# A selective scan's skip term moved from GpSimd to TensorE, and one input term in twelve from VectorE to GpSimd

## The edit

TensorE makes the skip term: x_main times a diagonal matrix of D, accumulated in PSUM as the first product of a batch. ScalarE makes the two diagonals once, ahead of softplus. GpSimd makes the input term where N % 12 == 5 (11 states of 128), from u and a row of B that a DMA spreads over the partitions, into a tile in SBUF; VectorE made these before. The spreading matrix `sel` is replaced by a column of the identity, broadcast. Three loops ahead of the scan, on ScalarE, VectorE and TensorE, are unrolled.

```diff
+        POOL_EVERY, POOL_FIRST = 12, 5
+        def on_pool(N):
+            return N % POOL_EVERY == POOL_FIRST
         def on_dve(N):
-            return N % 3 == 2
+            return N % 3 == 2 and not on_pool(N)
...
+            def row_for_pool(N):
+                b, n_ = N // NS, N % NS
+                at_least(sp, sc["pown"], pool_terms(N))
+                sp.dma_start(b_row[:, :], bc_d[n_:n_ + 1, b * L:(b + 1) * L].to_broadcast([P, L])).then_inc(row_in, 16)
...
-                at_least(sp, sc["hc"], item(2 * G - 7))
+                at_least(sp, sc["hc"], 2 * G - 6)
                 src = bc_d[NS + n_:NS + n_ + 2, b * L:(b + 1) * L]
                 sp.dma_start(cs[G % 4], src.unsqueeze(0).to_broadcast([P, 2, L])).then_inc(cs_in[G % 4], 16)
+                if on_pool(2 * G + POOL_FIRST):
+                    row_for_pool(2 * G + POOL_FIRST)
...
-            def skip_term(b):
-                M = b * ITEMS
-                at_least(pool, sc["ns"], M - 2)
-                for g in range(NG):
-                    last = nc.gpsimd.tensor_scalar(hc[M % 3][:, g, :], xm[:, g, b * L:(b + 1) * L], Dp[:, g:g + 1], None,
-                                                   ALU.mult)
-                last.then_inc(sc["hc"], 1)
+            def own_input(N):
+                b, k = N // NS, pool_terms(N)
+                pool.wait_ge(row_in, 16 * (k + 1))
+                pool.wait_ge(sc["u"], b + 1)
+                if k:
+                    pool.wait_ge(sc["scan"], N - POOL_EVERY + 1)
+                nc.gpsimd.tensor_tensor(term[:, :, :], u[b % 2], b_row[:, :].unsqueeze(1).to_broadcast([P, NG, L]),
+                                        ALU.mult).then_inc(sc["pown"], 1)
...
             for b in range(NB):
-                skip_term(b)
                 for n_ in range(NS):
                     output_term(b * NS + n_)
+                    if b * NS + n_ + 4 < NM and on_pool(b * NS + n_ + 4):
+                        own_input(b * NS + n_ + 4)
                     if n_ == 3 and b + 1 < NB:
                         input_product(b + 1)
...
+            for g in range(NG):
+                link(nc.scalar.activation(diag_D[:, g * P:(g + 1) * P], ident[:, :], ACT.Copy, scale=Dp[:, g:g + 1]))
...
             def scan(N):
-                if on_dve(N):
+                source = term[:, :, :] if on_pool(N) else ps[N % 2][:, :, :]
+                if on_pool(N):
+                    dve.wait_ge(sc["pown"], pool_terms(N) + 1)
+                elif on_dve(N):
...
-                at_least(dve, sc["hc"], item(N - 3))
+                at_least(dve, sc["hc"], N - 2)
...
+            def skip_terms(b):
+
+                at_least(pe, sc["y"], b)
+                for q in range(TPB):
+                    for g in range(NG):
+                        nc.tensor.matmul(ps[2][:, q // 2, (q % 2) * DI + g * P:(q % 2) * DI + (g + 1) * P],
+                                         xm[:, g, b * L + q * P:b * L + (q + 1) * P], diag_D[:, g * P:(g + 1) * P],
+                                         start=q % 2 == 0 and g == 0, stop=False, skip_group_check=True)
...
                 if N >= 2:
-                    M = item(N - 2) - 1
-                    if M % ITEMS == 1:
-                        output_sum(M - 1)
-                    output_sum(M)
+                    if (N - 2) % NS == 0:
+                        skip_terms((N - 2) // NS)
+                    output_sum(N - 2)
```

More of the change, by code:

```diff
@@ L110, in mamba_moe_attention_moe_kernel @@
             arena = early.enter_context(nc.sbuf_tensor("arena", [P, 40, L], f32))
-            sel = early.enter_context(nc.sbuf_tensor("sel", [NS, NS, P], f32))
+            b_row = early.enter_context(nc.sbuf_tensor("b_row", [P, L], f32))
+            term = early.enter_context(nc.sbuf_tensor("term", [P, NG, L], f32))
         ring = arena[:, 16:36, :]
@@ L194, in mamba_moe_attention_moe_kernel @@
         ZERO, IDENT, MASKED, TABLES = range(1, 5)
-        carried = sem("carried")
         made_pe, made_act = sem("made_pe"), sem("made_act")
@@ L213, in mamba_moe_attention_moe_kernel @@
         ln = [sems(f"ln{k}", "mom root " * (k > 1) + "num " * (k > 0) + "norm tr xT") for k in range(4)]
-        pre = sems("pre", "wk wk_hi wk_lo x_lo conv xm xp dtr split dtp absd soft dsum dt")
+        pre = sems("pre", "wk wk_hi wk_lo x_lo conv xm xp dtr split dtp soft dt")
         bc_sent = [sem(f"bc_sent{k}") for k in range(2)]
@@ L217, in mamba_moe_attention_moe_kernel @@
         cs_in = [sem(f"cs_in{k}") for k in range(4)]
-        sc = sems("sc", "u bt btc ut utc da dbt dbx bb own scan hc ns y")
+        row_in = sem("row_in")
+        sc = sems("sc", "u bt btc ut utc da dbt dbx bb own pown scan hc ns y")
         po = sems("po", "z sz gated tr gc o add")
@@ L249, in mamba_moe_attention_moe_kernel, with pool_terms @@
         NM = NB * NS
+        POOL_EVERY, POOL_FIRST = 12, 5
+        def on_pool(N):
+            return N % POOL_EVERY == POOL_FIRST
         def on_dve(N):
-            return N % 3 == 2
+            return N % 3 == 2 and not on_pool(N)
+        def pool_terms(N):
+            return sum(on_pool(m) for m in range(N))
         def dve_terms(N):
-            return N // 3
+            return sum(on_dve(m) for m in range(N))
         def act_terms(N):
[L258 to L263, removed]
+            return N - dve_terms(N) - pool_terms(N)
+        diag_D = Wk[:, 0, :]
         smalls = []
@@ L295, in barrier, with fours @@
             eng.wait_ge(phase_done, ended(n))
[L297 to L315, removed]
+        def fours(one):
+            for b in range(NB):
+                one(b, b % 4)
         def thrice_unrolled(first, second, third):
@@ L387, in turn @@
             return before + i // slots
-        def carry(eng):
-            eng.sem_inc(carried, 1)
         sz, gy = [[ring[:, r + 2 * j:r + 2 * j + 2, :] for j in range(2)] for r in (0, 4)]
@@ L585, in _ @@
                     .then_inc(pre["x_lo"], 1)
-            link(nc.gpsimd.memset(sel[:, :, :], 0.0))
-            link(nc.gpsimd.affine_select(out=sel[:, :, :], in_=sel[:, :, :], compare_op=ALU.not_equal, fill=1.0,
-                                         base=0, pattern=[[-1, NS], [0, P]], channel_multiplier=1))
             link(nc.gpsimd.memset(eps[:, :], LN_EPS))
@@ L612, in input_product @@
                 nc.gpsimd.tensor_tensor(u[b % 2], dt[:, :, w], xm[:, :, w], ALU.mult).then_inc(sc["u"], 1)
-            def skip_term(b):
-                M = b * ITEMS
-                at_least(pool, sc["ns"], M - 2)
-                for g in range(NG):
-                    last = nc.gpsimd.tensor_scalar(hc[M % 3][:, g, :], xm[:, g, b * L:(b + 1) * L], Dp[:, g:g + 1], None,
-                                                   ALU.mult)
-                last.then_inc(sc["hc"], 1)
+            def own_input(N):
[6 more added lines that the diff above has]
+                                        ALU.mult).then_inc(sc["pown"], 1)
             def output_term(N):
-                M = item(N) - 1
                 pool.wait_ge(cs_in[N // 2 % 4], 16 * (N // 8 + 1))
-                at_least(pool, sc["ns"], M - 2)
+                at_least(pool, sc["ns"], N - 2)
                 pool.wait_ge(sc["scan"], N + 1)
                 row = cs[N // 2 % 4][:, N % 2, :]
-                nc.gpsimd.tensor_tensor(hc[M % 3], h[N % 3], row.unsqueeze(1).to_broadcast([P, NG, L]), ALU.mult)\
+                nc.gpsimd.tensor_tensor(hc[N % 3], h[N % 3], row.unsqueeze(1).to_broadcast([P, NG, L]), ALU.mult)\
                     .then_inc(sc["hc"], 1)
@@ L741, in one @@
                     act.wait_ge(s["tr"], b + 1 + 2)
-                    carry(act)
                     dst = xT[:, bass.ds(b, 1), PAD:].rearrange("p o t -> p (o t)")
@@ L787, in copy_dt @@
                 act.wait_ge(pre["xp"], b + 1)
-                carry(act)
                 nc.scalar.activation(dtr[0:RANK, bass.ds(b, 1), :].rearrange("p o t -> p (o t)"), ps[3][R0:R1, j, :],
                                      ACT.Copy).then_inc(pre["dtr"], 1)
-            thrice_skewed(act, evacuate(0, TRB, lnw, lnb), silu_conv, copy_dt)
+            thrice_unrolled(evacuate(0, TRB, lnw, lnb), silu_conv, copy_dt)
             nc.scalar.preload_act_table_set("natural_log_exp_and_others")
@@ L805, in softplus @@
                     last = nc.scalar.activation(a[:, g, :], ps[j][:, g, :], ACT.Abs, bias=dtb[:, g:g + 1])
[L806 to L809, removed]
+                link(last)
+                link(nc.scalar.activation(a, a, ACT.Exp, scale=-1.0))
                 nc.scalar.activation(own, a, ACT.Ln, bias=1.0)\
                     .then_inc(pre["soft"], 1)
-            fours(act, softplus)
+            fours(softplus)
             barrier(act, 3)
@@ L846, in _ @@
             for N in range(NM):
-                if not on_dve(N):
+                if not on_dve(N) and not on_pool(N):
                     input_term(N)
@@ L1256, in soft_dt @@
```

(37 more changed lines are left out.)

## The computation

```python
x_main = jax.nn.silu(jnp.swapaxes(x_conv, 1, 2))
A = -jnp.exp(A_log)
x_dbl = x_main @ x_proj_w
dt, B_ssm, C_ssm = jnp.split(x_dbl, [DT_RANK, DT_RANK + D_STATE], axis=-1)
dt = jax.nn.softplus(dt @ dt_proj_w + dt_proj_b)
dA = jnp.exp(A[None, None] * dt[..., None])
dBx = dt[..., None] * B_ssm[:, :, None, :] * x_main[..., None]
def scan_fn(h, inp):
    dA_t, dBx_t, C_t = inp
    h = dA_t * h + dBx_t
    y_t = jnp.einsum('bdn,bn->bd', h, C_t)
    return (h, y_t)
...
y = y + x_main * D_param[None, None, :]
```

## Where the time went without the edit

| | before |
|---|---|
| time, median of 3 runs | 1147.38 us (1147.31 to 1149.69) |
| the profiled execution | 1149.59 us, span 1147.6 us |
| TensorE busy (page) | 905.3 us, 79% |
| VectorE busy | 838.4 us, 73% |
| ScalarE busy | 771.6 us, 67% |
| GpSimd busy | 711.6 us, 62% |
| all 128 scans | 284.9 us, 2271 ns each |
| all 128 output terms | 298.9 us, 2361 ns each |

### Profiler output for the unedited kernel

The page is one execution under the profiler, slowest core; times in us unless marked ns, Lnnn a source line. Parts: engine busy times, 40 slices in busy tenths (PEclk is TensorE's granted clock), DMA queues, the critical chain, the costliest instruction groups (busy, mean ns, idle before and its releaser), DMA issues.

```text
span 1147.6 us, 16155 instructions
## 1 busy us (share of the span) xinstructions
PE 905.3 (79%) x4818; PEld 688.0 (60%) x4818; DVE 838.4 (73%) x1474; ACT 771.6 (67%) x1554; POOL 711.6 (62%) x536
## 2 busy tenths in 40 slices
PE   1999577877777777777756999995778766999982
PEld 0764266656666565666654777773555645777771
DVE  6424598999999999954756777765577657887856
ACT  1347678888888788843333888884656634888866
POOL 0120288998998989960677545427765555377760
PEclk9997588999999999967966999997887867999995
DMA  4000476766677668610112477722211114465416
GB/s 113 5 7 7 133 193 199 225 174 183 219 211 191 176 197 237 183 26 1 42 52 87 113 200 205 201 66 64 52 36 38 36 40 120 124 171 156 130 33 204
DMA packets 127879, 139.20 MB, mean 121 GB/s; under 512 B 16054, under 2 KB 86181, under 8 KB 127796
## 3 DMA queue, kind: packets, MB, share of 16 engines
q1 hardware_dynamic: 117892, 121.15, 37.8%
q0 software_dynamic: 9088, 16.94, 4.7%
q10 hardware_dynamic: 816, 0.11, 0.1%
HBM read 76.86 MB, written 63.11 MB: 122 GB/s over the span
## 4 chain that ended last, share of the span: by engine, by line
PE 50%; DVE 17%; ACT 15%; POOL 8%; issue 7%; DMA 2%; DVEq 0%; SPq 0%; POOLq 0%; ACTq 0%; PEldq 0%
PE ps L1656 9%; PE ps L1657 8%; PE ps L1658 8%; DVE arena L1281 7%; POOL arena L628 5%; PE ps L1744 3%; PE ps L1714 3%; PE ps L1929 2%; ACT arena L841 2%; ACT arena L831 2%; PE ps L1888 2%; ACT arena L830 2%; PE ps L1752 2%; PE ps L2002 1%; PE ps L1808 1%
## 5 line engine op out<-in xcount | busy, mean ns | idle before, releaser
L628 POOL TENSOR_TENSOR arena<-arena 128x1024 f32<-128x1024 f32 x128 | 298.9, 2361 | 36.0 <-DVE arena L1281 32.3
L1281 DVE TENSOR_TENSOR_SCAN arena<-arena,ps 128x1024 f32<-128x1024 f32 x128 | 284.9, 2271 | 20.7 <-PE ps L1744 12.9
L653 POOL DMA_INDIRECT xs<-hx,slot x128 | 127.7, 998 | 100.6 <-DVE slot L1359 63.9
L1714 PE MATMUL ps<-ident,arena 128*128 128x128 f32 x1088 | 149.5, 289 | 17.2 <-POOL arena L628 14.3
L1714 PEld LDWEIGHTS ps<-ident,arena 128*128 128x128 f32 x1088 | 131.7, 149 | 24.9 <-POOL arena L628 20.9
L1744 PE MATMUL ps<-ident,arena 128*128 128x128 f32 x688 | 102.5, 297 | 55.7 <-DVE arena L1281 41.2
L841 ACT ACTIVATE arena<-arena,bT 128x256 f32<-128x256 f32 x344 | 145.4, 494 | 0.0
L1744 PEld LDWEIGHTS ps<-ident,arena 128*128 128x128 f32 x688 | 81.3, 151 | 98.5 <-ACT arena L841 80.3
L676 POOL DMA_INDIRECT yd<-yb,dest x92 | 94.5, 1027 | 53.9 <-ACT yb L948 32.0
L830 ACT ACTIVATE arena<-softplus_dt,Aneg 128x512 f32<-128x512 f32 x128 | 91.7, 716 | 41.7 <-DVE arena L1281 41.7
L1496 DVE TENSOR_TENSOR h_lo<-hs,h_hi 128x512 fp32r<-128x512 f32 x90 | 71.6, 809 | 43.3 <-ACT h_hi L927 43.2
(11 more groups left out here) (284 smaller groups left out, 2159.6 us busy)
## 6 DMA issues: line engine op xcount, KB each, us to landing
xs<-zero SPq DMA_DIRECT2D x16, 2340.0 KB, 11.3
arena<-bc_rows SPq DMA_DIRECT2D x64, 512.0 KB, 5.4
x_blk<-xs SPq DMA_DIRECT2D x52, 260.0 KB, 3.0
w_raw<-in_L_ffn_w SPq DMA_DIRECT2D x58, 128.0 KB
ys<-yb SPq DMA_DIRECT2D x29, 256.0 KB, 2.6
big<-yd SPq DMA_DIRECT2D x8, 512.0 KB, 4.8
w_raw<-in_L_ffn_Wg SPq DMA_DIRECT2D x23, 128.0 KB
w_raw<-in_L_ffn_Wu SPq DMA_DIRECT2D x23, 128.0 KB
```

The costliest lines, as they stand in the source:

```text
L628: nc.gpsimd.tensor_tensor(hc[M % 3], h[N % 3], row.unsqueeze(1).to_broadcast([P, NG, L]), ALU.mult)\
L653: pool.indirect_dma_start(out=xs, out_offset=bass.IndirectOffsetOnAxis(ap=slot[:, q, t:t + 1], axis=0), in_=hx[:, t, :], in_offset=None).t ...
L1281: nc.vector.tensor_tensor_scan(h[N % 3].rearrange("p g t -> p (g t)"), dA[N % 2].rearrange("p g t -> p (g t)"), ps[N % 2][:, :, :].rearran ...
L1714: return nc.tensor.matmul(out_, in_, ident[:, :], is_transpose=True, start=first_, stop=False, skip_group_check=True)
```

## Forecast, written ahead of the run

VectorE and GpSimd, stalling on each other, were taken to bound the scan stage, GpSimd setting a 43.4 us floor per batch. 6.4 us less over the batches, 0.5 us given back ahead: 1141.5 us, 8 times in 10 between 1134 and 1148.

## On the chip

Run time went up by 1.9%.

| | before | after |
|---|---|---|
| time, median of 10 runs each | 1147.08 us (1144.84 to 1149.69) | 1168.43 us (1163.03 to 1174.45) |
| ratio to before | | 1.0189, 95% interval 1.0164 to 1.0214 |
| span of the profiled execution | 1147.6 us | 1163.9 us |
| VectorE's last sum copy of the scan stage starts | 507.97 us | 526.44 us |
| from there to the end | 639.6 us | 637.5 us |

The change made the kernel 21 us slower; the forecast was 1141.5 us. The last two rows of the table place it: the scan stage ends 18.5 us later, and what follows is no longer than it was. These two rows are of one execution each, whose spans differ by 16.3 us where the medians differ by 21.4. The scan stage of the kernel before runs from 128 to 508 us of its span, about 380 us, and not 360.

A forecast was written before the change was run, and what follows sets the result against it.

The forecast's parts named there:

- The skip products and the added products cancel on GpSimd: Scan stage: GpSimd loses 16 skip products (25.0 us), gains 11 input terms (26.0 us), plus 1.0 us in all.
- balanced pair: Scan stage: VectorE (84.63 of 90 us busy) and GpSimd (83.65) hand three buffers to and fro, each stalling on the other's bursts.
- VectorE's 13.5 us come through by half, 6.4 us: Scan stage: VectorE loses 11 products, 13.5 us; half comes through, a batch at about 44.7 us, 6.4 us less.
- TensorE's skip matmuls are even: Scan stage: TensorE takes the skip as 64 real matmuls and drops 11 spreads; taken as even.
- The row for GpSimd is not waited for: Scan stage: GpSimd's row is requested about eight states ahead, some 22 us, so it should not be waited for.
- The unrolled loops bring nothing: Ahead of the scan: the unrolled loops were put at nothing.
- The stage lies at 128 to 492 us: The change was said to act in the scan stage, placed at about 128 to 492 us.
- The strongest way to the other side: Scan stage: GpSimd can't catch up, VectorE waits for buffers, skip matmuls delay input terms; 0.4 us more per batch, 1151 us.

## Review

### Why the prediction was wrong

It placed the time at 1141.5 us; it was 1168.43. The main cause is the work that the change puts on GpSimd. Its 11 added products cost about 15 us by their time alone, and about as much again because they leave their result in SBUF, where the scan that reads it and GpSimd's own products exclude each other. The chain of kernels, each one step from the next, in ratios to the kernel before, with the start of VectorE's last sum copy in the trace of each:

| kernel | ratio | step | last sum copy |
|---|---|---|---|
| before | 1 | | 507.97 us |
| skip term moved to TensorE, `sel` replaced and the loops unrolled | 0.9996 | -0.04% | 507.34 us |
| and 11 products off VectorE, made as 0.22 us stubs on GpSimd, scans reading PSUM | 0.9919 | -0.77% (8.8 us) | 495.67 us |
| and the 11 products in full on GpSimd, scans still reading PSUM | 1.0052 | +1.33% (15.3 us) | 517.61 us |
| and the scans reading them in SBUF: the change | 1.0189 | +1.37% (15.7 us) | 526.44 us |

The intervals of these ratios are 0.0018 to 0.0032 either way, so each of the last three steps is clear of them, but its size is known to 3.5 to 4.6 us only. The traces, one execution each, divide the loss otherwise: 21.9 us for the time of the products and 8.8 us for the contention. The sum of the two is 31 us by either measure.

- *The skip products and the added products cancel on GpSimd, 25.0 against 26.0 us.* This is the step that failed. They are equal in busy time and not in worth. Without its skip products, and with nothing taken from VectorE, the kernel took 1147.21 us, as before: GpSimd merely waited 59.7 us ahead of its output terms in place of 36.0. The added products, with VectorE relieved of 11 of its own, cost 15.3 us. The prediction had read GpSimd's 83.65 of 90 us as the other half of a balanced pair. The rows that name waits said otherwise. Who waited for GpSimd's output terms, first before the change, then after it (us, times; L1714 and L1703 are TensorE's sums, L1281 and L1271 the scans):

```profile
  PEld ps L1714: 20.9, 26
  PE ps L1714: 14.3, 20
  DVE arena L1281: 0.2, 1
```

```profile
  PEld ps L1703: 48.5, 36
  PE ps L1703: 39.0, 31
  DVE arena L1271: 10.8, 10
```

  Before the change VectorE waited for GpSimd at its scans once, for 0.2 us. It waited 12.9 us for TensorE, of which 10.5 us were ahead of the first scan of all, and 5.4 us for ScalarE. What GpSimd did hold was TensorE, 14.3 us ahead of its sums. Without the skip products that was still 12.3 us; with the added products and the scans reading PSUM it was 37.0 us, and VectorE waited 8.6 us for GpSimd itself. Two things differ between the products that went and those that came: their place in the batch, and VectorE's load beside them. No run separates these two, and none has the skip products back with VectorE relieved.
- *A product costs the same wherever its result lies.* This was assumed without being said, and it is the other term that is missing from the sum. GpSimd's product went to SBUF, where VectorE's had gone to PSUM. The scan then had both its inputs in SBUF and took 4.34 us in the median for 2.27, and the GpSimd instruction that it met took up to 4.39 for 2.36. With the scans reading PSUM again, and all else equal, every one of both kinds was back at its length and the kernel at 1155.32 us. The Trainium skill, "Trainium Kernel Development and Optimization", section "Key Constraints", says that GpSimd cannot access PSUM, by which its product could not have gone where VectorE's went; no run here tried it.
- *VectorE's 13.5 us come through by half, 6.4 us.* Not with the products on GpSimd: even without the contention that kernel was 0.52% (6.0 us) slower than the one before. The 13.5 us were worth 8.8 us where the GpSimd products were cut to stubs, which is near the half, but there GpSimd also had 23.6 us less to do than the prediction counted on.
- *TensorE's skip matmuls are even.* Right: with them alone the ratio was 0.9996. They are busy 19.4 us after the change; against them TensorE has 64 transposes of the skip term less (1024 in place of 1088, 146.2 us in place of 149.5), and 11 spreads.
- *The row for GpSimd is not waited for.* Right: its 11 loads land 6.4 us (median) after issue, and GpSimd was never idle ahead of the products (0.0 us).
- *The unrolled loops bring nothing.* Right as far as the ratio 0.9996 of the kernel with them and the skip part shows.
- *The stage lies at 128 to 492 us.* It ends later, at 508 us; the sum goes by batches and doesn't use this.
- *The strongest way to the other side.* The prediction named it: GpSimd without time to catch up. It priced it at 1151 us; with the contention removed, the kernel took 1155.32 us. It left this outside its range, with 0.12 for any slower outcome, and it had no word on the contention.

The meetings are no fixed price per piece. When VectorE made the same 11 products and wrote them to SBUF, the scans took 2441 ns, GpSimd bore 20.3 us, and the kernel took 1146.87 us, as before. There GpSimd had idle time: in six of the 11 meetings it had waited for a scan and started after the next one, so the scan came first. In the changed kernel GpSimd has a backlog, and ten of the 11 scans come while one of its products runs. Six of them had waited for GpSimd to end an output term and free a buffer of h; it had started its next product about 0.2 us ahead of them, so they waited out nearly all of that product. So the two added costs belong together: the added work makes the backlog, and the backlog makes the contention dear. With all 42 such products of VectorE in SBUF the kernel took 1190.03 us.

Through which handshake the 15.3 us of added GpSimd time reach VectorE isn't settled. With TensorE's sums put one state later its wait for GpSimd fell from 37.0 to 7.2 us, yet the ratio only from 1.0052 to 1.0019, within the intervals. The traces point to several ways at once. With the products in full, and not as stubs, VectorE was idle 8.6 us more for GpSimd's output terms, 6.2 us more for TensorE's input terms and 6.0 us more for the sums of the batches, and 3.2 us less for ScalarE.

### What to carry to other kernels

Don't net work that leaves an engine against work that comes to it: look first who waits for that engine. Here VectorE had waited for GpSimd at its scans 0.2 us in all, and taking 25.0 us of work off GpSimd alone brought nothing that could be measured. Adding 23.6 us to it, with VectorE relieved of 11 products, cost about 15 us. The busy time of an engine gives neither of the two. And when a product moves between VectorE and GpSimd, look at which memory its result lands in and who reads it there: a scan that had one input in PSUM and gets both from SBUF took turns with the GpSimd products beside it, in all 11 cases here.

### What the runs showed of the hardware

- A scan of 1024 elements a partition takes 2.27 us with its inputs in SBUF and PSUM and also with both in SBUF (minimum 2268 ns): the second SBUF input costs nothing by itself. Beside a GpSimd product of 2.36 us the two run one after the other: the scan's span grows to 4.34 us and the product's to 4.39 us.
- Who pays is decided by who comes first, and by how much of the running instruction is left. With GpSimd mostly waiting for scans, 11 such scans cost VectorE 11 x (2441 - 2271) = 1.9 us and GpSimd 20.3 us. With GpSimd working from a backlog they cost VectorE 17.0 us and GpSimd 21.8.
- VectorE's product of an SBUF and a PSUM operand took 1228 ns written to PSUM and 1221 ns written to SBUF.
